# The sine half of the rotary queries: halves exchanged by ScalarE, one product in place on VectorE

## The edit

ScalarE copies both halves of the queries out of the bank into the sine tile, exchanged and scaled (swap_halves). VectorE does the cosine product after that copy, which now frees the bank (q_cos), and multiplies the sine tile in place by a table whose halves are exchanged too (sin_swapped), in one operation over 128 partitions. In even slots the keys' products stand between the two. ScalarE makes the exchanged table in two more copies before the first queries. The keys' products lose their scalar factor of 1.

```diff
+            def swap_halves(n):
+                at_least(act, q_roped, n - 1)
+                act.wait_ge(q_done, n + 1)
+                for a, b in ((0, 64), (64, 0)):
+                    ins = act.activation(by_sin[n % 2][b:b + 64], q_ps[a:a + 64], ACT.Copy, scale=Q_SCALE)
+                ins.then_inc(q_swapped, 1)
...
             for i, t in enumerate((cos_t, sin_t)):
-                ins = act.activation(t[:, :].rearrange("p (i t) -> p i t", i=TILES), rope_ps[:, :, i, :], ACT.Copy)
+                act.activation(t[:, :].rearrange("p (i t) -> p i t", i=TILES), rope_ps[:, :, i, :], ACT.Copy)
+            for a, b in ((0, 64), (64, 0)):
+                ins = act.activation(sin_swapped[b:b + 64, :].rearrange("p (i t) -> p i t", i=TILES), rope_ps[a:a + 64, :, 1, :], ACT.Copy)
             ins.then_inc(rope_ready, 1)
             value_out(0)
-            for n in range(1, 4):
-                weight_hi(n)
+            weight_hi(1)
+            for n in range(2):
+                swap_halves(n)
+                weight_hi(n + 2)
...
                 exponentials(n)
+                if n + 2 < PAIRS:
+                    swap_halves(n + 2)
                 if n >= 1:
                     outputs(n - 1)
...
             def rotate_k(g):
                 at_least(dve, k_roped, g)
                 dve.wait_ge(k_done, g + 1)
-                rotate(k_ps, k_by_cos[:, :, :], k_by_sin[:, :, :], 1, 1.0, k_mul)
-
-            def rotate_q(n):
+                dve.tensor_tensor(k_by_cos[:, :, :], k_ps, for_heads(cos_t, 1), ALU.mult)
+                for a, b in ((0, 64), (64, 0)):
+                    ins = dve.tensor_tensor(k_by_sin[b:b + 64, 0, :], k_ps[a:a + 64, 0, :], sin_t[a:a + 64, :], ALU.mult)
+                ins.then_inc(k_mul, 1)
+
+            def queries_cos(n):
                 at_least(dve, q_roped, n - 1)
-                dve.wait_ge(q_done, n + 1)
-                rotate(q_ps, by_cos[n % 2][:, :, :], by_sin[n % 2], 2, Q_SCALE, q_mul)
+                dve.wait_ge(q_swapped, n + 1)
+                dve.scalar_tensor_tensor(out=by_cos[n % 2][:, :, :], in0=q_ps, scalar=Q_SCALE, in1=for_heads(cos_t, 2),
+                                         op0=ALU.mult, op1=ALU.mult).then_inc(q_cos, 1)
+
+            def queries_sin(n):
+                dve.tensor_tensor(by_sin[n % 2], by_sin[n % 2], for_heads(sin_swapped, 2), ALU.mult).then_inc(q_mul, 1)
...
                 if n + 2 < PAIRS:
-                    rotate_q(n + 2)
+                    queries_cos(n + 2)
                     if n % 2 == 0:
                         rotate_k(n // 2 + 1)
+                    queries_sin(n + 2)
...
             def queries(n):
                 g, u = divmod(n, 2)
                 pe.wait_ge(wq_ready, n + 1)
-                at_least(pe, q_mul, n)
+                at_least(pe, q_cos, n)
```

More of the change, by code:

```diff
@@ L132, in build @@
         rope_rows = sb("rope_rows", [P, TILES, 2 * HEAD_DIM], F32)
-        cos_t, sin_t = sb("cos_t", [P, TOK], F32), sb("sin_t", [P, TOK], F32)
+        cos_t, sin_t, sin_swapped = (sb(t, [P, TOK], F32) for t in ("cos_t", "sin_t", "sin_swapped"))
         mask_raw = sb("mask_raw", [P, CORE_BATCHES, SEQ], I32)
@@ L217, in build @@
         q_done, q_mul, q_roped = sem("q_done"), sem("q_mul"), sem("q_roped")
+        q_cos, q_swapped = sem("q_cos"), sem("q_swapped")
         s_done, filled, max_ready = sem("s_done"), sem("filled"), sem("max_ready")
@@ L520, in _, with for_heads @@
             chain = Chain(dve, dve_step)
[L522 to L532, removed]
+            def for_heads(t, heads):
+                return t[:, :].unsqueeze(1).to_broadcast([P, heads, TOK])
             def rotate_k(g):
@@ L654, in _ @@
             chain.step(dve.tensor_scalar(pred[:, :, :], mask_raw[:, :, :], 0.0, None, ALU.is_equal))
-            rotate_q(0)
+            queries_cos(0)
+            queries_sin(0)
             weight_lo(2)
-            rotate_q(1)
+            queries_cos(1)
+            queries_sin(1)
             for n in range(PAIRS):
```

## What the kernel has to compute

```
def _rotate_half(x):
    x1, x2 = (x[..., :x.shape[-1] // 2], x[..., x.shape[-1] // 2:])
    return jnp.concatenate([-x2, x1], axis=-1)
q = (query @ Wq).reshape(nb, q_len, H, D).transpose(0, 2, 1, 3)
k = (key @ Wk).reshape(nb, q_len, KVH, D).transpose(0, 2, 1, 3)
...
q = q * cos + _rotate_half(q) * sin
k = k * cos + _rotate_half(k) * sin
...
scores = jnp.einsum('bhqd,bhkd->bhqk', q, k) / jnp.sqrt(jnp.float32(D))
```

## Baseline

| what | value |
|---|---|
| time, median of 3 runs | 209.54 us (lowest 208.6) |
| profiled execution, its time | 208.36 us |
| its span on the slowest core | 206.6 us |
| TensorE busy | 194.6 us, 94% of the span |
| VectorE busy | 126.9 us, 61% |
| ScalarE busy | 100.9 us, 49% |
| GpSimd busy | 82.8 us, 40% |
| sine products of the queries (VectorE) | 32 x 689 ns = 22.0 us |
| chain that ended last | TensorE 65%, VectorE 15%, DMA 5%, ScalarE 4%, GpSimd 3% |

### Profiler output for the unedited kernel

One profiled execution on the slowest core, in us unless ns is written; L12 is line 12 of the kernel. 1 busy time (PEld: TensorE's weight loads), 2 busy tenths in 40 slices (PEclk: granted clock), 3 DMA queues, 4 the chain that ended last, 5 costly groups with the idle time before them and its releaser, 6 DMA issues.

```text
span 206.6 us, 3808 instructions; the slowest of 8 cores (203.6 to 206.6 us)
## 1 busy us (share of the span) xinstructions
PE 194.6 (94%) x1378; PEld 154.9 (75%) x1378; DVE 126.9 (61%) x229; ACT 100.9 (49%) x291; POOL 82.8 (40%) x114
## 2 busy tenths in 40 slices
PE   7699999998999999799999989999989999999993
PEld 6237787888799888779889788897974446788880
DVE  2405756598866398988989997977433045522322
ACT  2305332456487436436444938775458504644440
POOL 4100123042503055728498489256252920433331
PEclk9999988996999999999999999999999999999998
DMA  6998999980750068029209506121141000000101
GB/s 156 221 284 245 293 323 331 311 288 16 264 195 3 0 207 247 6 76 312 69 3 296 165 3 230 56 62 34 54 157 63 5 0 0 3 0 5 51 3 51
DMA packets 14051, 26.27 MB, mean 127 GB/s; under 512 B 1552, under 2 KB 8208, under 8 KB 13008
## 3 DMA queue, kind: packets, MB, share of 16 engines
q1 hardware_dynamic: 13664, 25.24, 39.5%
q10 hardware_dynamic: 272, 0.52, 0.8%
q0 software_dynamic: 96, 0.26, 0.4%
HBM read 24.24 MB, written 0.52 MB: 120 GB/s over the span
## 4 chain that ended last, share of the span: by engine, by line
PE 65%; DVE 15%; DMA 5%; issue 5%; ACT 4%; POOL 3%; SPq 1%; POOLq 0%; DVEq 0%; ACTq 0%
PE ps L751 19%; PE ps L797 10%; PE ps L882 8%; PE ps L740 7%; DMA m_gu<-in_wqkv 5%; PE ps L801 5%; DVE by_sin L530 5%; PE ps L893 4%; PE ps L762 4%; PE ps L784 3%; PE ps L729 3%; DVE wo_lo L571 3%; DVE by_cos L527 2%; DVE wq_lo L547 1%; POOL m_down L385 1%
## 5 line engine op out<-in xcount | busy, mean ns | idle before, releaser
L337 POOL TENSOR_TENSOR q_rot<-by_cos,by_sin 128x512 f32<-128x512 f32 x16 | 20.6, 1288 | 31.7 <-DVE by_sin L530 31.7
L422 ACT ACTIVATE probs<-ps,neg_max 128x64 f32<-128x64 f32 x64 | 19.2, 313 | 16.5 <-DVE neg_max L566 16.4
L342 POOL TENSOR_TENSOR probs<-probs,row_inv 128x256 f32<-128x256 f32 x16 | 9.8, 613 | 42.2 <-DVE row_inv L583 42.2
L751 PE MATMUL ps<-xr_hi,wq_hi 128*128 128x256 f32 x128 | 23.0, 303 | 3.2 <-DVE by_sin L530 3.2
L882 PEld LDWEIGHTS ps<-c_t,m_gu 128*128 128x128 f16 x352 | 21.3, 98 | 5.4 <-ACT by_cos L511 0.6
L882 PE MATMUL ps<-c_t,m_gu 128*128 128x128 f16 x352 | 22.9, 219 | 0.3 <-ACT by_cos L511 0.3
L547 DVE TENSOR_TENSOR wq_lo<-raw,wq_hi 128x1024 fp32r<-128x1024 f32 x16 | 21.8, 1364 | 1.7 <-ACT wq_hi L447 1.5
L751 PEld LDWEIGHTS ps<-xr_hi,wq_hi 128*128 128x128 f32 x128 | 18.2, 197 | 6.2 <-issue 6.1
L530 DVE SCALAR_TENSOR_TENSOR by_sin<-ps,sin_t 64x512 f32<-64x512 f32 x32 | 22.0, 689 | 0.4
L447 ACT ACTIVATE wq_hi<-raw 128x1024 fp32r<-128x1024 f32 x16 | 16.9, 1058 | 10.9 <-PE ps L751 7.0
L751 PE MATMUL ps<-xr_lo,wq_hi 128*128 128x256 f32 x128 | 21.3, 291 | 0.0
(11 more groups left out here) (106 smaller groups left out, 352.3 us busy)
## 6 DMA issues: line engine op xcount, KB each, us to landing
raw<-in_wqkv SPq DMA_DIRECT2D x7, 1280.0 KB, 10.0
wo<-in_wo SPq DMA_DIRECT2D x8, 1024.0 KB, 5.6
m_gu<-in_wqkv SPq DMA_DIRECT2D x8, 256.0 KB, 8.2
raw<-in_wqkv SPq DMA_DIRECT2D x2, 512.0 KB, 8.5
h_hi<-in_w_gu SPq DMA_DIRECT2D x1, 704.0 KB, 14.4
h_lo<-in_w_gu SPq DMA_DIRECT2D x1, 704.0 KB, 15.6
raw<-tern_d SPq DMA_DIRECT2D x32, 22.0 KB, 1.9
acc<-in_x ACTq DMA_DIRECT2D x1, 512.0 KB, 3.8
```

The costliest lines, as they stand in the source:

```text
L337: pool.tensor_tensor(q_rot[n % Q_BUFS][:, :, :, :].rearrange("p b h q -> p h b q"), by_sequence(by_cos[n % 2][:, :, :]), by_sequence(by_si ...
L422: ins = act.activation(probs[n % 2][:, b, :], s_bank(n)[:, b * SEQ:(b + 1) * SEQ], ACT.Exp, bias=neg_max[:, n % 2, b:b + 1], accum_out=row ...
L751: ins = pe.matmul(q_ps[:, j, :], a[:, k, c], b[:, k, :], start=(s == 0), stop=(s == len(steps) - 1))
```

## On the chip

Slower: a run takes 2.0% more time than it did.

The changed kernel takes 212.46 us (median of 4 runs, 212.21 to 214.17), the kernel before 209.07 us in the same comparison. The ratio is 1.0197, 95% interval 1.013 to 1.0264: slower by 2.0%, where 206.8 us and a gain were forecast. That it is slower is clear of the noise; whether by more than 2% is not. One execution of before took 479.51 us, far outside all others, and is left out of the ratio.

What follows compares the result with a forecast made beforehand. TensorE, 94% busy, was taken as the bound, losing loop time only to a late VectorE. Of at most 3.5 + 0.9 us, less GpSimd's comparisons, later keys and table copies, 2.4 came off: about 209.2 to 206.8 us, range 205.0 to 209.4.

Steps and rivals of the forecast that it cites:

- the sum: Whole kernel: at most 3.5 + 0.9 us won on TensorE, some kept or spent elsewhere; 2.4 us off, about 209.2 to 206.8.
- 3.5 + 0.9 us: Loop over pairs: TensorE's loss to late VectorE, 3.5 us over eight pairs from 65.97 to 136.27, plus 0.9 us wait at 47.49.
- GpSimd's comparisons and the later keys: Loop over pairs: they keep some of the at most 3.5 + 0.9 us gain on TensorE; no separate size given.
- The bank free earlier: Most pairs: ScalarE's copies run while VectorE is on a weight remainder, so the queries' bank comes free about a microsecond earlier.
- The sizes: Each pair: new sine product about 0.65 us, ScalarE's two copies 1.2 us; VectorE gains 11 us in all, ScalarE gets 19 more.
- The two table copies: Ahead of the first queries: the two added table copies on ScalarE cost 0.1 to 0.3 us.
- The other way: Pairs 9 to 13: ScalarE over 90% busy, late exponentials, each pair loses 0.5 us: 211.5 us; slower overall had chance 0.05.

## Review

### Why the prediction was wrong

**The main cause** of the slower time is the place of the sine product, together with what it makes meet. In every second turn of the loop over the pairs VectorE now does the sine product behind the keys' products (1.28 us), and GpSimd's sums and its comparison for the feed-forward weights, which VectorE waits for in turn, cannot start before it. There the comparison also meets VectorE's weight remainder, the low part of the next query weights, and lasts 3.6 instead of 2.64 us. (In the slots between, the comparison meets it too, since the two now start 0.04 instead of 0.15 us apart; this stays when the call is moved.) With only that call moved ahead of the keys' products the changed kernel took 203.69 us instead of 212.46, 2.45% less than the kernel before.

Both parts are needed for the loss. With the weight remainder cut to 64 of 1024 columns in slots 5 to 9 (a slot is one turn of the loop over the 16 pairs of heads) the comparisons were back at 2.64 to 2.68 us, and the changed order took 207.22 us, 0.7% less than the kernel before; with the sine product ahead the same cut gave 203.23 us, the same within the interval as without it. The round of VectorE and GpSimd over slots 4 to 6 took 26.3 us before, 29.4 after, 26.5 with the cut, and 25.0 with the call moved. Of its 3.1 us more, 3.0 are three comparisons of 1.0 us more each; VectorE's own part came to 0.3 us more, 0.5 more in an even slot and 0.7 less in an odd one.

Of the 4.4% that the order costs, 1.8% are there with the remainder cut. 1.3 us of these lie between pairs 6 and 15, where the comparisons are then equal, and are the order's own. 2.5 us lie between pairs 2 and 6, where the remainder was whole in every run: there the changed order also has a keys' sum of 1.71 instead of 0.74 us and a fall of TensorE's clock on most cores, and what each gives is left open.

**The step that failed** is the sum. It took the 3.5 + 0.9 us that TensorE lost to a late VectorE as what was to be won, since VectorE was 80 to 90% busy, allowed that GpSimd's comparisons and the later keys would keep some of it, and so took 2.4 us off. It had no term that could make the time longer through GpSimd. The comparisons and the later keys kept all of it and cost more: the round between the two engines grew by 3.1 us over three slots. VectorE's lateness in slots 5 to 8 was not set by its load as a whole. In the kernel before, with a microsecond of the weight remainder taken off in each of these slots, the round stayed at 26.3 us. What counts is the stretch from the inverse sums to the end of the sine product, which releases GpSimd, and in even slots the change made it longer, 2.68 us instead of 2.15. VectorE waited 3.0 us for GpSimd before, and 10.0 us after, though it had less to do. VectorE's waits between 60 and 135 us, kernel after:

```profile
DVE tern L637 <- POOL m_down L386: 10.0, 4, 2.5
```

and kernel before:

```profile
DVE tern L625 <- POOL m_down L385: 3.0, 4, 0.7
```

What the sum left out was the order within the slot, which the diff shows: the keys' products moved from behind the query's sine product, where they had covered GpSimd's work, to ahead of it. Nor did it have a term for instructions that grow beside each other, or for TensorE's clock. The gain itself was there: with the call moved, pairs 6 to 15 took 76.7 us instead of the 79.5 of the kernel before, 2.8 of the 3.5 us that the forecast had counted.

**The bank free earlier: right.** It was said that the PSUM bank of the queries would come free about a microsecond sooner. In slots 4 to 7 the last product that reads it now ends 0.75 us after the start of the inverse sums instead of 2.15, and TensorE's wait for the bank fell from 3.2 to 0.5 us.

**The sizes: right.** The sine product was put at 0.65 us and took 0.69; the copies at 0.60 each and took 0.59; VectorE was to save 11 us and saved 11.6. The two table copies were put at 0.1 to 0.3 us in the kernel's time; they took 0.77 us together ahead of the first queries, and since the start of the loop also moves by up to 3.5 us from core to core with the loads, what they cost the kernel is left open.

**The other way, ScalarE too full in pairs 9 to 13, so that its exponentials come late: wrong**, though its 211.5 us came near, which is luck. With call order alone changed, and the same work on ScalarE, the kernel took 203.69 us, and pairs 6 to 15 took 76.7 us, against the 76.0 that nine undisturbed pairs of the kernel before would take.

**TensorE's clock made it larger.** The granted clock over two stretches of the kernel after (us, busy of TensorE, its weight loads, VectorE, ScalarE, GpSimd, then the clock as a share of full speed, the DMA share and GB/s):

```profile
85.00:91.00 6.00, 5.26 (x29) 5.21 (x30) 3.78 (x6) 2.04 (x10) 5.24 (x3) 0.72 0.01 3
...
122.00:128.00 6.00, 4.73 (x27) 4.73 (x28) 4.66 (x7) 2.81 (x11) 6.00 (x7) 0.72 0.09 11
```

Ahead of the queries in them TensorE stood idle 1.73 and 1.42 us for the probabilities (the first time behind a comparison of 3.6 us, the second behind five expansions that took 5.4 instead of 3.2 us), and part of each stretch then ran at 1.2 instead of 2.4 GHz: queries of 4.38 and 4.37 us instead of 2.82, 3.1 us together. At 104.7 us it had idled 0.51 us, and from 104 to 110 us the clock stayed at 1.00. On the slowest cores, waits of 3.7 us against 2.0 before, and these 3.1 us, less the 0.75 us that three slightly longer sets of queries (3.09, 3.06 and 3.06 us) had cost before, make 4.1 of the 4.4 us lost between pairs 6 and 15. Six of the eight cores had only the first of the two falls, and lost 2.8 us there. A stall need not end in a dip: all eight cores had this second wait, of 1.4 us, and the clock fell behind it on two; on core 4 the granted clock of the stretch was 1.00. Before pair 6 there is a fall as well, at pair 4, on six cores after and on one before; it costs 1.1 to 1.5 us. The Trainium skill, "TensorE: Matmul & The Clock Gate", section "Part 1: The HAM clock gate (the "warmup" mystery)", says that the slow clock is the default and that activity lifts it; the trace agrees, with full clock before the waits and 0.72 granted behind two of them.

**What stands still beside what.** The comparison took 3.67 us beside a whole weight remainder of 1.22 us, and 2.68 beside one cut to 0.23; the remainder has two inputs in SBUF, the on-chip memory. The Trainium skill, "SBUF — State Buffer", section "SBUF: two separate sides", says that a VectorE instruction with two SBUF inputs and a GpSimd instruction that reads SBUF exclude each other, and that whichever starts first blocks the other for the whole instruction. This case agrees that one is held up beside the other. It differs in who and how long: a comparison of 2.64 us that started 0.15 us ahead held the remainder up by 0.56 us only (1.78 instead of 1.22), one that started 0.7 us ahead did not hold it up at all, and one that started 0.04 us ahead was itself 1.0 us longer.

### What to carry to other kernels

When work is taken off an engine, look at what its remaining instructions wait for and what they release: here VectorE's idle time in front of GpSimd's result grew from 3.0 to 10.0 us, and its load was no measure of what could be won. The wait by itself is none either: with the weight remainder cut it stayed at 10.0 us while the time fell from 212.46 to 207.22 us. Put the instruction that releases another engine first and the work that is waited for only later behind it; the same five instructions of VectorE in another order were worth 8.8 us, collisions and clock included. And when start times between VectorE and GpSimd shift, hold the durations of unchanged instructions of both beside each other, not only their counts.

### What the runs showed of the hardware that was not expected

- About a tenth of a microsecond lies between the two cases of who pays: with GpSimd's comparison 0.14 to 0.16 us ahead of VectorE's weight remainder, VectorE lost 0.56 us and GpSimd nothing; 0.02 to 0.05 us ahead, GpSimd lost 1.0 us and VectorE nothing. It is so on all eight cores of the kernels before and after; that the start alone decides it is not shown, as no run moved the start and nothing else.
- Collisions that cost GpSimd 1.0 us each need not cost the kernel anything that can be measured: with the sine product ahead, two of them remained (3.67 us), and removing them moved the ratio from 0.9755 to 0.9752.
- ScalarE's copy of 64 partitions x 512 took 0.59 us, as long as its 0.60 us for 128 x 512; VectorE's product of 64 x 512 took 0.69 us and that of 128 x 512 also 0.69. An exchange of halves by two instructions costs twice, on either engine.
